# A graph attention layer on one core: the turn of the next step's radial features moved ahead of the gathered products

### What is the reference?

```python
h = relu(layernorm(x))
xm = h @ W_n2m.T;  xl = xm @ Wl.T + bl;  xr = xm @ Wr.T + br      # 6250 x 128 each
e = (rbf @ W_r2m.T) @ We.T                                        # 206250 x 128, and one self loop a node
u = leaky_relu(xl[src] + xr[dst] + e, 0.2)
logits = einsum('ehd,hd->eh', u, att)                             # 8 heads of 16
alpha = segment_softmax(logits, dst)
out = segment_sum(xl[src] * alpha, dst) + bias
x = x + out @ W_m2n.T
```

### What was edited?

The turn of the next step's rbf (L797) moves from behind the xl products to between the rbf products and the xl products. ScalarE's copy of it moves from behind relu to ahead of relu. The first products of each half of z wait for the same half of the previous uT instead of for both halves.

```diff
@@ tensor
-                    if inside(k - 1, STEPS):
-                        pe.wait_ge(u_ready, Z * k)
                     for h in range(SPLIT):
+                        if inside(k - 1, STEPS):
+                            pe.wait_ge(u_ready, Z * (k - 1) + (2, Z)[h])
                         for part in range(PARTS):
                             nc.tensor.matmul(z_ps[h], parts_of(xr_parts, w[h], part),
...
-                    pe.wait_ge(gathers[s % RING], (r * (UNROLL // RING) + s // RING + 1) * GATHERED)
-                    for h in range(SPLIT):
-                        for i in range(PT):
-                            mm = nc.tensor.matmul(z_ps[h][:, i::PT], xl_g[:, s % RING, i * SPLIT + h], ident[:],
-                                                  start=False, stop=i == PT - 1)
-                        mm.then_inc(z_done, 2 + h)
                 if inside(k + 1, STEPS):
...
                     if inside(k - LAG - 1, STEPS):
                         pe.wait_ge(added, TICK * (k - LAG))
                     nc.tensor.transpose(rbfT_ps, rbf[:, n], ident[:]).then_inc(rbfT_done, 1)
+                if inside(k, STEPS):
+                    pe.wait_ge(gathers[s % RING], (r * (UNROLL // RING) + s // RING + 1) * GATHERED)
+                    for h in range(SPLIT):
+                        for i in range(PT):
+                            mm = nc.tensor.matmul(z_ps[h][:, i::PT], xl_g[:, s % RING, i * SPLIT + h], ident[:],
+                                                  start=False, stop=i == PT - 1)
+                        mm.then_inc(z_done, 2 + h)
@@ scalar
+                if inside(k + 1, STEPS):
+                    act.wait_ge(rbfT_done, k + 2)
+                    nc.scalar.activation(rbfT[:, (s + 1) % 2], rbfT_ps, ACT.Copy).then_inc(rbfT_ready, 1)
                 if inside(k, STEPS):
                     for h in range(SPLIT):
                         act.wait_ge(z_done, Z * k + (2, Z)[h])
                         if inside(k - 1, STEPS):
                             act.wait_ge(u_ready, Z * (k - 1) + (2, Z)[h])
                         nc.scalar.activation(relu[:, h], z_ps[h], ACT.Relu, scale=1.0 - SLOPE).then_inc(relu_ready, 2 + h)
-                if inside(k + 1, STEPS):
-                    act.wait_ge(rbfT_done, k + 2)
-                    nc.scalar.activation(rbfT[:, (s + 1) % 2], rbfT_ps, ACT.Copy).then_inc(rbfT_ready, 1)
```

### What did one profiled run look like?

One profiled execution on the slowest core, in us unless ns is written; L12 is line 12 of the kernel. 1 busy time (PEld: TensorE's weight loads), 2 busy tenths in 40 slices (PEclk: granted clock), 3 DMA queues, 4 the chain that ended last, 5 costly groups with the idle time before them and its releaser, 6 DMA issues. The chain is left out here.

```text
span 2454.7 us, 70086 instructions
## 1 busy us (share of the span) xinstructions
PE 2269.0 (92%) x16556; PEld 1731.0 (71%) x16557; DVE 1509.0 (61%) x4210; ACT 1416.9 (58%) x4327; POOL 1712.5 (70%) x1897
## 2 busy tenths in 40 slices
PE   3868999989999999999999999999999999999977
PEld 2746777767776777677777776777677777777756
DVE  5734666656665666566666665666566656666676
ACT  2614666656665666566656665666566656666653
POOL 2677777777777777777777777777777777777201
PEclk9979999999999999999999999999999999999989
DMA  6244443434444444444444444434444334444117
GB/s 197 71 109 99 103 103 98 97 99 105 98 99 100 106 97 98 101 105 97 99 101 106 97 99 101 105 98 98 102 105 98 99 102 103 98 99 99 29 48 125
DMA packets 288528, 244.91 MB, mean 100 GB/s; under 512 B 168504, under 2 KB 259609, under 8 KB 287827
## 3 DMA queue, kind: packets, MB, share of 16 engines
q1 hardware_dynamic: 224846, 119.14, 21.0%
q0 software_dynamic: 60704, 120.20, 19.4%
q10 hardware_dynamic: 2532, 0.53, 0.1%
HBM read 228.23 MB, written 19.40 MB: 101 GB/s over the span
## 5 line engine op out<-in xcount | busy, mean ns | idle before, releaser
L761 POOL DMA_INDIRECT xl_g<-xl_table,src_tab x1708 | 1636.4, 958 | 522.8 <-issue 514.6
L979 DVE SCALAR_TENSOR_TENSOR uT<-banks,relu 128x256 f32<-128x256 f32 x854 | 349.7, 423 | 499.9 <-issue 469.3
L842 PE MATMUL banks<-msg,onehot 128*128 128x177 f32 x3416 | 630.0, 327 | 7.8 <-DVE acc L958 4.3
L842 PEld LDWEIGHTS banks<-msg,onehot 128*128 128x128 f32 x3416 | 514.2, 190 | 171.4 <-issue 168.4
L892 ACT ACTIVATE relu<-banks 128x256 f32<-128x256 f32 x854 | 318.8, 382 | 513.4 <-PE banks L787 466.8
L880 ACT ACTIVATE distance<-iota_n,minus_slot 128x128 f32<-128x128 f32 x1708 | 541.3, 392 | 0.6
L787 PE MATMUL banks<-ident,xl_g 128*128 128x128 f32 x3416 | 504.3, 292 | 14.4 <-DMA xl_g<-xl_table,src_tab 14.2
L958 DVE TENSOR_TENSOR acc<-acc,banks 128x177 f32 x854 | 289.6, 339 | 326.0 <-PE banks L842 217.0
L787 PEld LDWEIGHTS banks<-ident,xl_g 128*128 128x128 f32 x3416 | 422.0, 194 | 68.8 <-DMA xl_g<-xl_table,src_tab 18.5
L777 PE MATMUL banks<-onehotT,xr_parts 128*128 128x256 bf16 x2562 | 358.6, 277 | 34.3 <-issue 25.0
L885 ACT ACTIVATE onehot<-distance 128x512 f32<-128x512 f32 x427 | 268.9, 630 | 100.4 <-PE banks L842 88.1
(11 more groups left out here) (194 smaller groups left out, 1515.8 us busy)
## 6 DMA issues: line engine op xcount, KB each, us to landing
slot_bc<-slot_dram SPq DMA_DIRECT2D x427, 128.0 KB
xl_g<-xl_table,src_tab POOLq DMA_INDIRECT x1708
rbf<-in_edge_attr SPq DMA_DIRECT2D x854, 32.0 KB
masks<-masks_dram SPq DMA_DIRECT2D x864, 12.1 KB
x_sb<-in_x SPq DMA_DIRECT2D x6, 1024.0 KB, 18.7
out<-in_x SPq DMA_DIRECT2D x16, 336.0 KB
out<-result POOLq DMA_DIRECT2D x6, 896.0 KB, 9.6
xl_table<-lr_sb SPq DMA_DIRECT2D x49, 64.0 KB, 1.5
```

Source lines behind the costliest of these rows:

```text
L761: pool.indirect_dma_start(out=xl_g[:, k % RING, t], out_offset=None, in_=xl_table, in_offset=bass.IndirectOffsetOnAxis(ap=src_tab[:, e:e + ...
L842: mm = nc.tensor.matmul(U_ps[h], onehot[:, j % 2, t], msg[:, j % 2, t], start=i == 0, stop=i == PT - 1)
L979: nc.vector.scalar_tensor_tensor(out=uT[:, s % 2, h * PIECE:(h + 1) * PIECE], in0=z_ps[h], scalar=SLOPE, in1=relu[:, h], op0=ALU.mult, op1 ...
```

### How long did it take before?

| what | value |
|---|---|
| time, median of 3 runs | 2454.69 us (2451.64 to 2457.39) |
| profiled execution, its time and its span | 2456.47 us, 2454.7 us |
| busy: TensorE, GpSimd, VectorE, ScalarE | 2269.0, 1712.5, 1509.0, 1416.9 us |
| 1000 to 1500 us: TensorE busy, granted clock | 482.77 us, 0.99 |
| same stretch: L797 waits for L958 | 10.4 us in 12 waits |
| same stretch: L777 idle, "issue" | 6.9 us in 2 waits |
| whole span: L787 waits for gathers | 14.2 us in 14 waits |

### What did the forecast say?

TensorE, lagging 24 us behind the gathers, was taken as the bound. Two late steps lose 1.2 + 0.9 = 2.1 us a batch, 107 us over about 51 batches, giving 2560 us, 8 times in 10 between 2520 and 2590 us.

### Faster or slower?

Change in run time: +7.0%.

The changed kernel takes 2632.85 us, median of 10 runs (2600.68 to 2642.93), against 2454.06 us for the kernel before in 10 runs (2450.87 to 2458.73). It is 179 us slower, and outside the forecast range. The ratio is 1.0704, 95% interval 1.0668 to 1.0740; it leaves out the two slowest of the ten runs (2640.52 and 2642.93 us), which fell in a slow state.

What follows compares the result with a forecast made beforehand.

Steps and rivals of the forecast that it cites:

- the forecast range: Time of the changed kernel: 2560 us predicted, 8 times in 10 between 2520 and 2590 us.
- TensorE sets the pace: Edge loop: TensorE lags 24 us behind the last gather, its products without gaps between the named waits.
- the split frees nothing: Products of z: in the steps read, uT is done before TensorE asks, so splitting its wait gains nothing.
- Two late steps of eight, and their waits: Two steps a batch lack room, as VectorE does batch work before the accumulation: 1.0 and 0.7 us lost.
- the step after the chain of scans: The turn already waits 0.88 us for the accumulation; xl products that ran inside would come after: 1.0 us lost.
- the step after the raising: Accumulation ends at 1239.56 us, turn could ask at 1239.01 us; the xl products end 0.7 us later.
- the 107 us of the prediction's sum: Whole edge loop: 2.1 us lost a batch over about 51 batches.
- Nothing off that path gives it back.: Outside TensorE's path in the edge loop: nothing recovers the 107 us; the gathers then wait for ring places.
- 0.2 us to each late step: Both late steps: preceding products end some 0.2 us later behind their own turn, delaying uT and batch work (estimate).
- the 2.1 us of the prediction: Loss per batch of eight steps: 1.2 us and 0.9 us in the two late steps.
- The step that failed: Sum over the two late steps: counts only lost time, 2.1 us a batch, with no term for the clock.

### Why the prediction had the right way and too small a size

**The main cause.** In two steps of every eight, the turn of the next step's rbf has to wait until VectorE has read the second aggregate out of the bank that both use, because VectorE is late with batch work there. The change put four xl products, about 1.0 us, behind that wait instead of inside it or ahead of it. With the old order in these two steps alone the kernel took 2454.99 us, against 2457.57 us for the kernel before and 2632.85 us for the changed one. The loss comes in two forms. TensorE's steps get longer by the waits: a batch of eight steps at the full clock takes 41.23 us instead of 39.81, which is 72 us over 51 batches. And the idle stretches bring its granted clock down, which makes up the rest, about 107 of the 179 us: the runs of the changed kernel show clocks of 0.934 to 0.951, those of the kernel before 0.978 to 0.983. The profiled run of the changed kernel spent 167 us more at the low level of the clock than that of the kernel before, worth some 77 us (estimate); with the 72 us that is 149 us, and the two runs lie 147 us apart. That the idle stretches do this was shown by filling the waits with products of zero weights. The order stayed, a batch at the full clock was no shorter (41.40 us), and yet the kernel took 2515.06 us at a clock of 0.986, 118 us less than the changed one. This is a little more than the clock had cost, since 0.986 lies above the clock of the kernel before.

**TensorE sets the pace, and the split frees nothing.** The prediction said that TensorE lags behind the gathers, that uT and the rbf copy are there in time in the steps it had read, and that the gathers would end up waiting for ring places. Right: with the wait for uT split by halves and nothing else changed the kernel took 2459.01 us against 2457.57, with the earlier copy kept only in the six steps that have room it took 2454.99 us, no gain that shows, and the gathers wait 176.0 us in the changed kernel.

**Two late steps of eight, and their waits.** The prediction named the step after the chain of scans and the step after the raising, and said that the rest have room. Right: the waits measured 2.05 and 0.73 us, against 0.88 and none. It priced the two steps at 1.0 and 0.7 us, and they grew by 0.98 and 0.72 us. Summed over the span the waits rose from 44.8 to 150.9 us, by 106 us. That this comes near the 107 us of the prediction's sum is chance: the sum is of lost time, and the lost time of the steps is 72 us.

**"Nothing off that path gives it back."** This was wrong in a small way, and one term beside it was too large. The prediction added 0.2 us to each late step for uT and the batch work, which would come later (0.4 us a batch, an estimate); the two steps grew by no more than the 1.7 us without it. And the six other steps take 4.43 to 4.44 us instead of 4.48, which gives 0.28 us a batch back. So a batch at the full clock grew by 1.42 us and not by the 2.1 us of the prediction: 72 us over 51 batches, and not 107.

**The step that failed.** The sum took the price of a wait to be its length. It says nothing of the clock, and so put the larger term at nothing. After a 2 us wait, TensorE's products ran for some microseconds at half the clock: the granted clock was 0.57 in 4 us after one of them, and 0.50 in 6 us after the next. A batch with such a stretch took 42.9 and 44.7 us instead of 41.2. The measured 72 us for the steps and some 107 us for the clock make up the 179 us. The prediction's two errors go opposite ways: its own 107 us for the steps and the clock's term together would have given about 2668 us, above what was measured. Without the clock's term the range ended at 2590, under every one of the ten runs. Not every wait does this: of four batches in a row with the same wait, two kept a clock of 1.00. That goes with the wide spread of the changed kernel's times, 37 us over eight runs against 8 us over ten runs of the kernel before.

The page "TensorE: Matmul & The Clock Gate" of the Trainium skill (section "What's actually happening") says that activity releases a throttle which otherwise halves the clock. The trace agrees in the two levels, 1.00 and 0.50, and the run with filled waits agrees in the direction.

**What stays open.** Why one such wait lowers the clock and the next, equal one does not is not shown by these runs. The changed kernel was not run beside the experiments, so its distance to them rests on the kernel before, which took 2454.06 us at the one time and 2457.57 at the other. Giving the turn a bank in which nothing else is written or read was not tried. The page "PSUM — Partial Sum Buffer" of the Trainium skill (section "PSUM bank collisions raise a hardware error") says that two engines must not access one bank within the same partition at the same time. By that rule the wait cannot simply be dropped, since the turn and the accumulation both span all 128 partitions here; no run here shows what would happen.

### What carries over to other kernels?

Before an operation is moved ahead of others on an in-order engine, compare the end of its input with its new place in every kind of step: here six steps of eight had room, and two gave the whole loss. Work that needs nothing belongs in front of a wait, and not behind it. On TensorE, price an added wait by its length and by what the clock does after it: here 72 us of longer steps came with some 107 us lost to a lower clock. More work in the wait can then be faster: 20 useless products a batch took the kernel from 2633 to 2515 us.

### What did the runs show of the hardware that was not expected?

In the changed kernel's loop TensorE is busy for over 90% of the time (461.97 of 500 us), and yet 30 of its 55 waits of about 2 us (1.6 to 2.2) were followed by the granted clock at half. In the two cases shown above the fall came not in the gap, but after some 1.6 us of work behind it in the one and at once in the other. Shorter waits did it less often: with the old order in both late steps 11 of 48 waits of about 1.0 us were followed by it, and in the kernel before none of 51 waits of up to 1.02 us, but all seven of 3.3 to 3.9 us. Products whose weights are all zero kept the clock up: 0.99 to 1.00 from 300 to 2200 us, where the changed kernel had 0.93 to 0.97.
